# A graph network on one core: two of sixteen scalings handed to VectorE, and the order of small work around the sums changed

## What was changed

Steps 5 and 12 of each batch but the last two are scaled by VectorE with one multiply each, in place of ScalarE's four activations. The pieces of the transposed one-hots are 17 steps long, 49 of them, in place of 47 of 18 steps. The comparison that makes `twice` goes from VectorE to GpSimd, and its store from block 46 to block 20. The companion of the last attention layer normalises a block at step 1 in place of step 9 of a batch, transposes it at step 4 in place of 11, projects it at step 12 in place of 15, and keeps it one batch earlier. In VectorE's batch the frame of the next batch, the one-hots and the register loads of the block numbers (`accs`) stand elsewhere, and so do two of TensorE's small products.

```diff
--- before.py
+++ after.py
@@ -77,10 +77,8 @@
     return min(UG, LIVE - k * UG)
 
 
-BY_DVE = ()
-HOTT = 18
-PIECES = -(-S // HOTT)
-assert PIECES < NB and PIECES * HOTT <= SP_
+BY_DVE = (5, 12)
+HOTT = -(-S // NB)
 
 
 def by_pool(k):
@@ -209,7 +207,7 @@
     gat_slot_dram = nc.dram_tensor("gat_slot_dram", (1, S), I32, kind="Internal").ap()
     window_dram = nc.dram_tensor("window_dram", (1, KG), I32, kind="Internal").ap()
     key_dram = nc.dram_tensor("key_dram", (1, S * H), FP, kind="Internal").ap()
-    hott_dram = nc.dram_tensor("hott_dram", (P, PIECES * HOTT * P), BF, kind="Internal").ap()
+    hott_dram = nc.dram_tensor("hott_dram", (P, NB * HOTT * P), BF, kind="Internal").ap()
     twice_dram = nc.dram_tensor("twice_dram", (UG * H, S * H), FP, kind="Internal").ap()
     slot_dram = nc.dram_tensor("slot_dram", (1, S), I32, kind="Internal").ap()
     dloc_dram = nc.dram_tensor("dloc_dram", (SP_, P), BF, kind="Internal").ap()
@@ -1177,12 +1175,10 @@
             nc.scalar.square(self.squares[:, i % 2], agg[:, i, 0:D]).then_inc(self.sq, 1)
 
         def act_end(self, act, i):
-            if i >= PIECES:
-                return
             act.wait_ge(self.piece_made, i + 1)
             act.dma_start(hott_dram[:, i * HOTT * P:(i + 1) * HOTT * P], self.piece[:]).then_inc(self.piece_out, 16)
             act.wait_ge(self.piece_out, 16 * (i + 1))
-            if i + 1 < PIECES:
+            if i + 1 < NB:
                 self.load_piece(act, i + 1)
 
         def act_last(self, act):
@@ -1209,7 +1205,7 @@
                 dve.wait_ge(self.factor, i + 1)
                 dve.wait_ge(self.squared, i + 1)
                 nc.vector.tensor_scalar(a, a, self.inv[:, 1:2], None, ALU.mult).then_inc(self.unit, 1)
-            elif at == 9 and i < PIECES:
+            elif at == 9:
                 dve.wait_ge(self.piece_in, 16 * (i + 1))
                 nc.vector.tensor_tensor(self.piece[:], self.piece[:], ps[7][:, P:P + 1].to_broadcast([P, HOTT * P]),
                                         ALU.is_equal).then_inc(self.piece_made, 1)
@@ -1311,6 +1307,8 @@
             @block.gpsimd
             def _(pool):
                 nc.gpsimd.memset(er_all[:, NB:NBA, :], 0.0).then_inc(cleared, 1)
+                pool.wait_ge(keys_in, 16)
+                nc.gpsimd.tensor_scalar(twice[:], twice[:], iota_p[0:UG * H], None, ALU.is_equal).then_inc(twice_made, 1)
 
             @block.vector
             def _(dve):
@@ -1348,8 +1346,6 @@
                         dve.wait_ge(inverse, g + 1)
                         nc.vector.scalar_tensor_tensor(out=off[:, groups[g]], in0=mvs[:, groups[g], 0], scalar=-1.0,
                                                        in1=rs[:, groups[g]], op0=ALU.mult, op1=ALU.mult).then_inc(offset, 1)
-                dve.wait_ge(keys_in, 16)
-                nc.vector.tensor_scalar(twice[:], twice[:], iota_p[0:UG * H], None, ALU.is_equal).then_inc(twice_made, 1)
 
             @block.scalar
             def _(act):
@@ -1411,7 +1407,7 @@
                     sp.lower_ap_dma(to)
                     sp.wait_ge(taken, i + 1)
                     sp.dma_start(to, ob[:, i % B]).then_inc(stored[i % B], 16)
-                    if i == NB - 3:
+                    if i == 20:
                         sp.wait_ge(twice_made, 1)
                         sp.dma_start(twice_dram, twice[:]).then_inc(twice_out, 16)
                     if i + 1 in x2_ends:
@@ -1640,13 +1636,13 @@
         def dve(self, dve, k, at):
 
             before = BATCH_OF.get(k - 1)
-            if at == 6 and before is not None and before % LAG == LAG - 1:
+            if at == 0 and before is not None and before % LAG == LAG - 1:
                 self.invert(dve, before // LAG)
             i = BATCH_OF.get(k)
             if i is None:
                 return
             by_head = agg[:, i, :].rearrange("p (h w) -> p h w", h=H)
-            if at == 9 and i >= LAG:
+            if at == 1 and i >= LAG:
                 self.normalise(dve, i - LAG)
             elif at == 3:
                 dve.wait_ge(self.added, self.banks + done_by(i))
@@ -1713,11 +1709,11 @@
             if i is None or i < LAG:
                 return
             j = i - LAG
-            if at == 11:
+            if at == 4:
                 if j:
                     pe.wait_ge(self.taken, j)
                 self.turn(pe, j, slot_bank)
-            elif at == 15:
+            elif at == 12:
                 self.times(pe, j, slot_bank)
 
         def copy_xt(self, act, j, bank):
@@ -1760,8 +1756,8 @@
 
         def sp(self, sp, k):
 
-            normed, asked, taken = (BATCH_OF.get(k - q) for q in (BEHIND, ASKED_BEHIND, BEHIND))
-            if normed is not None and normed >= LAG and k - BEHIND < KG:
+            normed, asked, taken = (BATCH_OF.get(k - q) for q in (KEPT_BEHIND, ASKED_BEHIND, BEHIND))
+            if normed is not None and normed >= LAG and k - KEPT_BEHIND < KG:
                 self.keep(sp, normed - LAG)
             if asked is not None:
                 self.residual_in(sp, asked)
@@ -2188,46 +2184,41 @@
                     n = k + 1 if k + 1 < KG else None
                     rescale(k, acc[0])
                     accumulate(k, 0, acc[0])
+                    weigh(k, BY_DVE[0])
+                    accumulate(k, 1, acc[1])
                     if n:
                         at = window(n)
                         fill(n)
                         frame(n, at)
-                    if BY_DVE:
-                        weigh(k, BY_DVE[0])
-                    accumulate(k, 1, acc[1])
                     accumulate(k, 2, acc[2])
+                    if k != KG - 2:
+                        one_hots(k, 1)
+                    accumulate(k, 3, acc[3])
                     if n:
                         copy_window(n)
-                    if k != KG - 2:
-                        one_hots(k, 1)
-                    rest_of = accs(k, 1)
-                    accumulate(k, 3, acc[3])
-                    acc = rest_of
+                    acc = accs(k, 1)
                     accumulate(k, 4, acc[0])
                     if n:
                         within_rows(n)
-                    rest_of = accs(k, 2)
                     accumulate(k, 5, acc[1])
                     accumulate(k, 6, acc[2])
                     if n:
                         across_rows(n)
                     accumulate(k, 7, acc[3])
-                    if BY_DVE:
-                        weigh(k, BY_DVE[-1])
-                    acc = rest_of
+                    weigh(k, BY_DVE[1])
+                    acc = accs(k, 2)
                     accumulate(k, 8, acc[0])
                     if n:
                         tops(n)
                     accumulate(k, 9, acc[1])
                     if n and n != KG - 1:
                         one_hots(n, 0)
-                    rest_of = accs(k, 3)
                     accumulate(k, 10, acc[2])
                     if n:
                         edge_sums(n)
                         logits(n)
                     accumulate(k, 11, acc[3])
-                    acc = rest_of
+                    acc = accs(k, 3)
                     accumulate(k, 12, acc[0])
                     if n:
                         growth(n)
@@ -2379,18 +2370,18 @@
                     sums(k, 0, 1)
                     if n:
                         er_of_edges(n, 0, er_rows(n, 0))
-                    sums(k, 1, 2)
+                    sums(k, 1, 3)
                     if n:
                         er_of_edges(n, 1, er_rows(n, 1))
-                    sums(k, 2, 3)
+                    sums(k, 3, 4)
                     if n:
                         turn_window(n)
-                    sums(k, 3, 5)
+                    sums(k, 4, 5)
+                    if n:
+                        er_of_edges(n, 2, er_rows(n, 2))
+                    sums(k, 5, 6)
                     if n:
                         el_of_edges(n)
-                    sums(k, 5, 6)
-                    if n:
-                        er_of_edges(n, 2, er_rows(n, 2))
                     sums(k, 6, 7)
                     if n:
                         er_of_edges(n, 3, er_rows(n, 3))
```

## What the kernel has to compute

```python
def _gat_layer(h, W, al, ar, src, dst, residual):
    feat = (h @ W).reshape(N, H, D)              # H = 4 heads of D = 64
    el = jnp.sum(feat * al[None], axis=-1)
    er = jnp.sum(feat * ar[None], axis=-1)
    e = jax.nn.leaky_relu(el[src] + er[dst], NEG_SLOPE)
    m = jax.ops.segment_max(e, dst, num_segments=N)
    m = jnp.where(jnp.isfinite(m), m, jnp.zeros_like(m))
    ex = jnp.exp(e - m[dst])
    den = jax.ops.segment_sum(ex, dst, num_segments=N)
    a = ex / jnp.maximum(den[dst], jnp.asarray(1e-09, ex.dtype))
    msg = a[:, :, None] * feat[src]
    out = jax.ops.segment_sum(msg, dst, num_segments=N)
    ...
x = _layernorm(x + _L0_gnn_ref(edge_index, x, edge_type_8, ...), axis=-1)
x = _layernorm(x + _L1_gnn_ref(x, edge_index, ...), axis=-1)
x = _layernorm(x + _L2_gnn_ref(x, src, dst, ...), axis=-1)     # three _gat_layer
x = _layernorm(x + _L3_gnn_ref(x, L3_gnn_W, edge_index), axis=-1)
```

## Where the time went without the edit

| | us |
|---|---|
| time, median of 3 runs | 6467.27 (6460.85 to 6473.88) |
| the profiled execution: its time | 6460.85 |
| its span | 6458.8 |
| TensorE busy | 4802.7 (74%) |
| VectorE busy | 4342.3 (67%) |
| ScalarE busy | 2893.3 (45%) |
| GpSimd busy | 4442.4 (69%) |

### Profiler output for the unedited kernel

One profiled execution on the slowest core, in us unless ns is written; L12 is line 12 of the kernel. 1 busy time (PEld: TensorE's weight loads), 2 busy tenths in 40 slices (PEclk: granted clock), 3 DMA queues, 4 the chain that ended last, 5 costly groups with the idle time before them and its releaser, 6 DMA issues. The chain is left out here.

```text
span 6458.8 us, 125258 instructions
## 1 busy us (share of the span) xinstructions
PE 4802.7 (74%) x17468; PEld 2896.0 (45%) x17468; DVE 4342.3 (67%) x12070; ACT 2893.3 (45%) x11529; POOL 4442.4 (69%) x4722
## 2 busy tenths in 40 slices
PE   9977777766666666788786887876777777676666
PEld 4445555544444443444443444443444444333333
DVE  5245655656666677787886878786788887555555
ACT  3310000000000046898995988885899997000000
POOL 0047777767777717777776777776777775777776
PEclk9988878877777887888987889897788898777787
DMA  6444444445555545555554555554555553544443
GB/s 208 146 147 123 122 123 122 122 132 170 169 167 168 168 144 152 158 161 163 161 157 117 158 152 156 153 150 115 146 158 161 158 160 111 152 116 116 116 116 106
DMA packets 504535, 936.44 MB, mean 145 GB/s; under 512 B 142521, under 2 KB 324050, under 8 KB 503609
## 3 DMA queue, kind: packets, MB, share of 16 engines
q0 software_dynamic: 220816, 608.37, 34.0%
q1 hardware_dynamic: 232144, 232.88, 11.9%
q10 hardware_dynamic: 50778, 87.19, 4.0%
HBM read 785.50 MB, written 142.49 MB: 144 GB/s over the span
## 5 line engine op out<-in xcount | busy, mean ns | idle before, releaser
L1909 POOL DMA_INDIRECT rows_a<-table,rows_tile x2310 | 2208.6, 956 | 843.0 <-issue 495.9
L2275 ACT ACTIVATE weighed_a<-rows_a,ex_a 128x64 f32 x9732 | 2357.6, 336 | 174.3 <-issue 112.9
L921 PE MATMUL ps<-rows_a,hot_a 128*128 x4980 | 1800.1, 496 | 723.0 <-DMA rows_a<-table,rows_tile 225.7
L2360 PE MATMUL ps<-weighed_a,hot_a 128*128 128x260 f32 x4980 | 1817.7, 474 | 146.0 <-ACT weighed_a L2275 80.6
L764 POOL DMA_INDIRECT rows_a<-table,rows_tile x1489 | 1412.2, 948 | 478.4 <-issue 290.0
L921 PEld LDWEIGHTS ps<-rows_a,hot_a 128*128 128x128 f32 x4980 | 1076.0, 241 | 1368.6 <-DVE agg L835 643.5
L835 DVE TENSOR_TENSOR agg<-agg,ps 128x256 f32 (+1 forms) x2490 | 1043.2, 419 | 935.5 <-PE ps L921 840.6
L2164 DVE TENSOR_TENSOR agg<-agg,ps 128x260 f32 x2490 | 1039.8, 418 | 391.7 <-PE ps L2360 319.7
L2360 PEld LDWEIGHTS ps<-weighed_a,hot_a 128*128 128x128 f32 x4980 | 930.2, 220 | 411.1 <-issue 197.9
L764 POOL DMA_INDIRECT rows_a<-table,row x759 | 720.6, 949 | 231.7 <-issue 153.6
L2463 ACT ACTIVATE root_a<-mv_a,eps 128x1 f32<-128x1 f32 x49 | 14.4, 294 | 946.8 <-DVE mv_a L2492 652.5
(11 more groups left out here) (363 smaller groups left out, 4192.4 us busy)
## 6 DMA issues: line engine op xcount, KB each, us to landing
rows_a<-table SPq DMA_DIRECT2D x6528, 1.0 KB
hott_a<-hott_dram SPq DMA_DIRECT2D x156, 512.0 KB
rows_a<-table SPq DMA_DIRECT2D x4608, 1.0 KB
rows_a<-table,rows_tile POOLq DMA_INDIRECT x3799, 3.6
table<-ob SPq DMA_DIRECT2D x48, 1024.0 KB, 4.4
rows_a<-table ACTq DMA_DIRECT2D x2304, 1.0 KB
hott_piece<-dloc_dram ACTq DMA_DIRECT2D x47, 576.0 KB
hott_dram<-hott_piece ACTq DMA_DIRECT2D x47, 576.0 KB
```

Of the source, the lines that this page charges most:

```text
L921: nc.tensor.matmul(ps[n % banks][:, 0:width], hot[:, m % nbuf, j, :], mine[n % 4], start=True, stop=True).then_inc(step_done, 1)
L1909: nc.gpsimd.indirect_dma_start(out=rows[:, t % GRING, :], out_offset=None, in_=table, in_offset=bass.IndirectOffsetOnAxis(ap=index[:, t:t ...
L2275: ins = nc.scalar.mul(step_heads(weighed[:, s, :])[:, h, 0:DH], steps[s % 4][h], ex[:, k % GV, s, h:h + 1])
L2360: nc.tensor.matmul(ps[j % banks][:, 0:W4], hot[:, j, :], weighed[:, j, :], start=True, stop=True).then_inc(step_done, 1)
```

## On the chip

Change in run time: +3.9%.

The changed kernel takes 6721.28 us (median of 4 runs, 6710.99 to 6725.75) against 6464.06 us before (6457.43 to 6473.88): a ratio of 1.0394, 95% interval 1.0376 to 1.0413. It is slower by 257 us; 14 us had been forecast. The profiled execution took 6718.15 us, its span is 6716.4 us.

A forecast was written before the change was run, and what follows sets the result against it. The prediction took GpSimd's gathers, 18.6 us per batch, to set the pace through most of each attention layer. Its terms, +15 - 5 + 8 - 4 = +14 us, gave 6481 us, range 6448 to 6550 us.

The forecast's parts named there:

- a gain of 5 us: Last attention layer, the tighter one: its earlier normalise and projection should give back about 5 us.
- The gathers' pace: Most of each attention layer: GpSimd's gathers set the pace, 18.6 us per batch, and other engines need only keep up.
- the slack of 0.5 us a batch: Attention layers: VectorE's chain, growing by 0.6 us per batch, was given 0.5 us of slack against the gathers' pace.
- 15 us for multiplies and order together: Three attention layers, 50 batches each: VectorE's chain runs about 0.1 us per batch over the pace, +15 us.
- The credit for ScalarE's relief: Attention batches: TensorE's projection no longer waits for ScalarE's copy, taking 1.3 us per batch off VectorE's chain growth of 1.9.
- 1.0 us a batch: VectorE's batch: register loads now directly before their use were estimated to add another 1.0 us.
- 8 us had been set: Second aggregation: two more pieces, the last behind the last block, make the layer end about 8 us later.
- a gain of 4 us: Near the end of the first attention table: the comparison, made early on GpSimd instead of VectorE, saves 4 us.
- the forecast sum of 4 us: Before the attention gathers: +8 us for two more pieces and -4 us for the comparison on GpSimd.
- The way to the other side: Attention layers: ScalarE the true limit beside the gathers, last layer gives 20 us, whole 6447 us; chance of faster 0.17.

## Review

### Why the prediction was wrong

**The direction was right and the size was wrong by a factor of eighteen.** 14 us were forecast, 257 us measured, outside the range of 6448 to 6550 us.

**The largest cause, by experiment, is a wait that the prediction did not see.** It took the earlier normalise, transpose and projection of the last attention layer for a gain of 5 us. They share one PSUM bank with the copy out of the previous projection, which ScalarE makes after its scaling up to step 7 of the same batch. With the transpose at step 4, TensorE can't go on until ScalarE has come to step 7. The trace after shows TensorE idle 38.3 us in 600 us for it, where the kernel before has no such wait. Moving only that copy from step 7 to step 2 took 105 us off the layer (1228.5 to 1123.5 us), the full worth of putting the whole companion back (1127.1 us). So in the changed kernel this wait is about 105 of the 257 us, and this term of the forecast had the wrong sign: 5 us less was forecast, about 105 us more came. With the companion's change alone on the kernel before, where ScalarE has all its scalings to make ahead of the copy, the kernel took 174 us more. The prediction had no row for the 5 us and did not follow the wait for `taken`, the count of the blocks copied out, across to ScalarE's program, where its release stands at step 7.

**How much of that is the clock is open.** In 600 us of that layer the granted clock fell from 0.87 to 0.70, and the step's matmul took 0.573 us on average against 0.469. TensorE was busy 471 us there, as before (473), with fewer steps done, and stood idle in nearly each batch behind that wait. In the two kernels with the wait the clock was 0.70 and 0.71, in the others 0.78 to 0.87. So wait and clock moved together, and their shares were not told apart. The clock by itself does not set the layer's time: with the companion as before the layer took 1127.1 us at 0.78, and with TensorE's small products put back too 1130.9 us at 0.84.

**The gathers' pace was read rightly, the slack beside it was not.** GpSimd does ask at its own pace in the kernel before, 1.25 us a tile without a longer wait, which makes 18.6 us a batch. But that shows only that GpSimd is not held up. Its ring holds 80 tiles, so it can run ahead of slower engines for a whole layer, and does: with the two multiplies alone it asked for as many tiles as before (475 and 476 in 600 us), while VectorE made 500 sums in place of 514. What GpSimd gained it waited for at the end of the layer, before its own scalings of the last two batches: 28.1 us in place of 0.9 in the first attention layer, 23.4 in place of 3.1 in the second, 51.8 in place of 19.6 in the third. These layers took 31, 17 and 32 us more. So in the kernel before, the chain through the other engines (logits, exponential, scaling, matmul, sum) ran level with the gathers in two layers and behind them in the third, and the slack of 0.5 us a batch, for which the prediction had no row, was not there. VectorE was busy for only 80% of the stretch, but its 2.4 us a batch of waits for TensorE were not room to fill: with 0.84 us of multiplies a batch went from 600 / 514 * 16 = 18.7 us to 600 / 500 * 16 = 19.2 us. That is 70 us in all, where the prediction had 15 us for multiplies and order together.

**The credit for ScalarE's relief was mis-sized.** TensorE's wait for ScalarE's copy was to vanish and shorten VectorE's chain by 1.3 us a batch. With the multiplies alone it vanished (41.3 to 0.8 us in 600 us). But VectorE's own waits for TensorE fell only from 77.4 us in 32.1 batches to 66.8 us in 31.3, that is from 2.4 to 2.1 us, so 0.3 us came through. ScalarE's wait for the logits grew from 29.3 to 104.2 us: ScalarE was relieved, and VectorE, which was loaded, makes what ScalarE waits for.

**The order costs about as much as the multiplies.** With the new order of small work alone, beside the pieces and the comparison, the kernel took 70 us more than before, 47 of them in the last attention layer; why most of it falls there is not shown. VectorE's scan waited 22 us in 600 us for edge products that TensorE makes a step later, and gaps of about 0.3 us opened between its sums, 50 times in 600 us, where the register loads now stand right before their use; 1.0 us a batch had been set for those loads, where the gaps come to 0.5 us, and nothing for the later products. Multiplies and order together, with the companion as before, cost 155 us, against 140 us for the two apart. It is the companion that costs less beside them: 181 us of its layer alone, 101 us on top of them.

**The small terms.** For two more pieces of one-hots 8 us had been set, for the comparison on GpSimd a gain of 4 us. The last piece stands behind the last block: from VectorE's scaling of the last block to the first step after the layer it takes 3.1 us in the kernel before and 8.1 us in the changed one (8.2 to 8.5 us in the four others with 49 pieces), so this tail costs 5 us. The comparison did not gain: it held a VectorE operation for 8.42 us in place of 0.42, 8 us longer, for 1.9 us that VectorE was spared. The changed kernel comes to its first attention gather only 3.2 us later, near the forecast sum of 4 us, but by luck. That gather comes at 2421.7 to 2424.5 us in the three kernels with 47 pieces and at 2427.2 to 2436.0 us in the five with 49 pieces and the comparison on GpSimd, on average 9 us later.

**The way to the other side** had ScalarE as the true limit beside the gathers. It fell with the multiplies alone: ScalarE got 1.9 us a batch less to do, and every attention layer became longer, by 17 to 32 us.

### What to carry to other kernels

When an instruction is moved in one engine's order, follow each semaphore that it waits on to the place of its release in the other engine's order, above all for a shared PSUM bank: here an operation seven steps earlier waited in nearly every batch for a copy that had stayed where it was. Idle time of a loaded engine is slack only if nothing of the chain that returns to it passes through the wait, and its busy share does not tell that. A producer with a deep ring, here of 80 tiles, shows no waits for most of a layer though the engines behind it are slower; look at how long it waits for them once its last tile is asked for. And orders of two engines that hand work to each other are best moved together: TensorE's half of the order put back alone cost another 86 us.

### What the runs showed of the hardware

A GpSimd comparison of 64x3328 fp32 in SBUF took 8.98 us against 1.94 us on VectorE. A VectorE operation with two SBUF operands that began 0.4 us behind it took 8.42 us in place of 0.42 and ended 0.2 us before the comparison did; one whose row begins 0.06 us behind it took 0.42 us (starts of GpSimd rows are rough). In each of four further kernels with the comparison on GpSimd a VectorE operation of that kind took 8.42 us at that place, whichever came to stand there, and none did there in the three kernels without it. The Trainium skill, page "SBUF — State Buffer", section "Who interferes with whom", says that a VectorE instruction with two SBUF inputs contends with a GpSimd instruction that reads SBUF, that the lock is exclusive, and that the order of issue decides which of the two blocks. The trace agrees, with 8.42 us for the later one. The new multiplies beside the gathers have two SBUF inputs as well, and the gathers' issue hardly felt them: 0.960 us each with the multiplies alone against 0.957 without.
